# K/V layer-norm statistics summed on chip from the transposed x, and a block's rows and b1 queued ahead of its expert weights

## Chip, cores and metric

One Trainium2 chip. All 8 of its cores run the same program on different data. The time is device microseconds (us) from the first to the last instruction of the slowest core; lower is better.

## What is computed

One pre-norm transformer layer over x of 8192 tokens by D = 2048. Layer norm, linear attention with 32 heads of 64, residual; layer norm, a mixture of 8 experts with the best two per token, residual.

```python
def _layernorm(x, eps=1e-5):
    m = jnp.mean(x, axis=-1, keepdims=True); v = jnp.var(x, axis=-1, keepdims=True)
    return (x - m) / jnp.sqrt(v + eps)
# attention, on h = layernorm(x)
q = relu(proj(Wq)); k = relu(proj(Wk)); v = proj(Wv)
kv = einsum('bhsd,bhse->bhde', k, v);  qkv = einsum('bhsd,bhde->bhse', q, kv)
normalizer = clip(einsum('bhsd,bhd->bhs', q, k.sum(axis=2)), 1e-06, None)
x = x + (qkv / normalizer) @ Wo + bo
# experts, on h = layernorm(x)
top_scores, top_idx = top_k(h @ gate_w.T + gate_b + bias, 2); gates = softmax(top_scores)
x = x + sum over the two experts e of gates[e] * (silu(h @ w1[e].T + b1[e]) @ w2[e].T + b2[e])
```

## The kernel before

Each core owns 1024 tokens, for which it computes queries, attention output and experts. Keys and values need all 8192 tokens, and every core computes them all for itself, its own 1024 first. Nothing is exchanged between cores. The inputs are x as rows (`xr`) and x transposed on the host (`xt`: for each tile of 128 tokens, feature on the partition, 16 pieces `dt` of 128 features by 128 tokens), both float32.

Stages, in order:

1. **K/V.** 64 tiles of 128 tokens, in NG = 16 groups of four. For each group 32 projections run (`i` counts all 512): eight 512-column weight chunks `c` (Wk and Wv in turn), and inside each chunk the group's four tiles `t`. One projection is 16 matmuls of 128x128 by 512 columns (L865) into PSUM bank 6 or 7 in turn. ScalarE moves each bank out with relu (keys, L776) or as it is (values, L779), scaled by `rstd` of the tile. After every eight projections `kv_products` (L849, 16 matmuls of 129 columns) adds keys times values to banks 0 to 5. All bf16 weights stay in SBUF (`RW`).
2. **The layer norm of stage 1** is what the change touches. VectorE takes the statistics from the rows: each tile of `xr` comes in two pieces of 512 KB, `bn_stats` (L520, L521) and `bn_aggr` (L524) give mean and variance per token, one token per partition; ScalarE takes the root (L761), VectorE the reciprocal (L528). The projection wants the mean along the free axis, since `xt` has features on partitions. So for each group of four tiles SP writes 512 means to DRAM (`meand`, L340), waits for that (L345), and reads them back broadcast to 128 partitions (L351). For the first two groups, the core's own tokens, `rstd` goes the same way. Then VectorE subtracts the mean from `xt` (L552; for own tokens also multiplies by `rstd`, L549 and L550) into the bf16 slot `xc_slot` (eight slots) that the matmuls read as stationary operand. `xt` too comes in pieces of 512 KB, three slots for each kind. SP's queue holds in order: the eight `xr` pieces of the group, three `xt` pieces, means out, wait, means in, five `xt` pieces.
3. **Casts.** wk and wv are loaded from float32 DRAM into bf16 SBUF by GpSimd's queue at the start (L423, 8 DMAs). All other weights are cast from DRAM to DRAM by the same queue during stage 1, 56 DMAs in all; the function `pace` holds number m back until projection 32 + 7.5 m is done.
4. **Queries and attention.** The own tokens' normalized x is kept in DRAM as `xnt` and read back at the end of stage 1. For each of 16 head pairs p: `q_proj` (L886), `attend` (L898, L901), VectorE clips the normalizer at 1e-6 (L575), ScalarE inverts it by Ln and Exp (L794, L795), VectorE multiplies (L577).
5. **Output projection** (L926), second layer norm, gating, and the routing that sorts tokens into NB = 23 blocks of 128 rows of one expert each.
6. **Experts.** Block b: transpose of the gathered rows `xg` (L990), first matmuls in three chunks (L1007), + b1 on VectorE (L718), silu on ScalarE (L834), transpose, second matmuls in three chunks (L1034), + b2 (L745), times gate (L836), scatter-add to `out` (L500). Expert weights sit in one set of six buffers. GpSimd's queue issues per block b, in this order: three w1 chunks for block b+1, each when block b's matmuls have read its buffer; b1 (one buffer, after the third add of b1); three w2 chunks; the gather of rows for b+2 (L464); b2; the scatter of b. Loads whose expert is that of the block before get an index out of bounds (`widx`, `bidx`) and move nothing, so weights travel only for 7 of the 22 later blocks.

Every engine runs its program in order; waits are on semaphores counted up by the work before.

## Time and profile before

| | |
|---|---|
| median of 3 runs | 3136.45 us (3132.53 to 3156.7) |
| the profiled execution's own time | 3147.04 us |
| its span, slowest core (core 4) | 3145.5 us |
| spans of the 8 cores | 3062.6 to 3145.5 us |
| PE busy | 2619.7 us (83%) |
| DVE, ACT, POOL busy | 638.8, 516.1, 313.6 us |
| DMA moved | 439.07 MB |

The profile is of one execution, on its slowest core. PE is TensorE's matmuls, PEld its weight loads, DVE is VectorE, ACT ScalarE, POOL GpSimd, SP SyncE (it only issues DMAs); SPq and POOLq are the engines' instruction queues. q1 is the DMA queue that SP fills, q0 that of GpSimd. `<-` after an idle time names what ended it. "L865" is line 865 of the kernel before.

### The profile page before, as it was taken

The numbers are of one execution on the slowest core, as the hardware profiler recorded it, in microseconds if no ns is written. First come the engines' busy times: TensorE is split into PE (matmuls) and PEld (weight loads), VectorE is DVE, ScalarE is ACT, GpSimd is POOL, SyncE is SP. The second block draws the span as 40 slices with busy tenths as digits, with TensorE's granted clock in tenths as the row PEclk, the third lists the DMA queues.
The fourth block names the chain that finished last, engine by engine and source line by source line (L and its number), as shares of the span: only waits on it lengthen the run. The fifth ranks groups of instructions, "written<-read, shape, count | busy, mean of one in ns | idle before, by whom it ended". The sixth has DMA issues, their size and how long they took to land.

```text
span 3145.5 us, 33422 instructions; the slowest of 8 cores (3062.6 to 3145.5 us)
## 1 busy us (share of the span) xinstructions
PE 2619.7 (83%) x13329; PEld 1240.7 (39%) x13329; DVE 638.8 (20%) x1036; ACT 516.1 (16%) x698; POOL 313.6 (10%) x303
## 2 busy tenths in 40 slices
PE   0088979878969969979979889999999577877898
PEld 0034434333434434434434334444444333443444
DVE  1032020201211112012020202210235422222222
ACT  0011111111111111111111111111342111111111
POOL 1000000000000000000000000000102033333343
PEclk9999989989989989989989999999999798988999
DMA  9756989989979779897888988514223667878730
GB/s 174 118 140 109 123 142 109 157 96 132 158 113 148 117 114 156 122 144 135 114 138 98 164 105 129 151 37 159 96 102 133 211 195 225 268 177 249 217 109 1
DMA packets 111464, 439.07 MB, mean 140 GB/s; under 512 B 52336, under 2 KB 52608, under 8 KB 96464
## 3 DMA queue, kind: packets, MB, share of 16 engines
q0 software_dynamic: 36144, 238.11, 46.1%
q1 hardware_dynamic: 75168, 198.82, 26.1%
q8 instruction: 109, 1.79, 0.3%
q14 instruction: 43, 0.35, 0.1%
HBM read 719.10 MB, written 150.04 MB: 276 GB/s over the span
## 4 chain that ended last, share of the span: by engine, by line
PE 48%; DMA 42%; another core or an unknown queue 4%; DVE 4%; issue 2%; ACT 0%; SPq 0%; POOL 0%; DVEq 0%; POOLq 0%; ACTq 0%
PE PS L865 26%; DMA RM<-xr 14%; DMA RM<-xt 9%; DMA RX<-xn,RB 7%; PE PS L1034 7%; DMA RB<-meand 6%; PE PS L1007 5%; DMA meand<-mv 4%; PE PS L926 4%; PE PS L886 4%; DMA rstdd<-rstd 1%; DVE RX L552 1%; PE PS L990 1%; PE PS L849 1%
## 5 line engine op out<-in xcount | busy, mean ns | idle before, releaser
L865 PE MATMUL PS<-RW,RX 128*128 128x512 bf16 x8192 | 1806.3, 383 | 368.2 <-DVE RX L550 171.0
L865 PEld LDWEIGHTS PS<-RW,RX 128*128 128x128 bf16 x8192 | 803.5, 99 | 1343.3 <-issue 410.2
L552 DVE TENSOR_TENSOR RX<-RM,RB 128x1024 bf16<-128x1024 f32 x112 | 134.6, 1223 | 919.4 <-DMA RB<-meand 470.3
L776 ACT ACTIVATE RM<-PS,rstd 128x512 bf16<-128x512 f32 x224 | 153.9, 687 | 794.6 <-PE PS L865 794.6
L1007 PE MATMUL PS<-RW,RX 128*128 128x512 bf16 (+1 forms) x1104 | 244.6, 381 | 18.6 <-DMA RW<-w1b,RB 17.5
L779 ACT ACTIVATE RM<-PS,rstd 128x512 bf16<-128x512 f32 x224 | 153.6, 687 | 603.7 <-PE PS L865 603.7
L520 DVE BATCH_NORM_STATS2 st<-RM 128x6 f32<-128x512 f32 x128 | 88.8, 694 | 542.0 <-DMA RM<-xr 538.6
L1034 PE MATMUL PS<-RW,RM 128*128 128x512 bf16 x736 | 176.8, 396 | 3.4 <-DMA RW<-w2b,RB 3.4
L1007 PEld LDWEIGHTS PS<-RW,RX 128*128 128x128 bf16 x1104 | 111.2, 103 | 141.5 <-issue 45.5
L926 PE MATMUL PS<-RW,RX 128*128 128x512 bf16 x512 | 114.8, 383 | 0.0
L886 PE MATMUL PS<-RW 128*128 128x512 bf16 x512 | 113.0, 379 | 0.0
L1034 PEld LDWEIGHTS PS<-RW,RM 128*128 128x128 bf16 x736 | 73.0, 102 | 87.7 <-issue 17.8
L836 ACT ACTIVATE RM<-RM,RB 128x2048 f32<-128x2048 f32 x23 | 46.1, 2003 | 347.5 <-DVE RM L745 347.5
L445 POOL DMA_DIRECT2D w1b<-w x24 | 12.2, 509 | 774.4 <-PE PS L865 774.4
L521 DVE BATCH_NORM_STATS2 st<-RM 128x6 f32<-128x512 f32 x128 | 86.5, 676 | 0.0
L990 PE MATMUL PS<-cb,RX 128*128 128x128 bf16 x368 | 30.8, 250 | 64.7 <-DMA RX<-xn,RB 64.7
L718 DVE TENSOR_TENSOR RM<-PS,RM 128x512 f32<-128x512 f32 (+1 forms) x69 | 44.0, 645 | 197.9 <-PE PS L1007 120.5
L745 DVE TENSOR_TENSOR RM<-PS,RM 128x512 f32<-128x512 f32 x92 | 57.1, 683 | 129.6 <-PE PS L1034 129.6
L449 POOL DMA_DIRECT2D w2b<-w x24 | 12.2, 510 | 672.5 <-PE PS L865 672.5
L470 POOL DMA_INDIRECT RW<-w1b,RB x66 | 66.5, 1007 | 123.2 <-PE PS L1007 89.3
L886 PEld LDWEIGHTS PS<-RW 128*128 128x128 bf16 x512 | 50.1, 98 | 60.2
L926 PEld LDWEIGHTS PS<-RW,RX 128*128 128x128 bf16 x512 | 49.8, 99 | 59.3 <-issue 3.5
(132 smaller groups left out, 992.0 us busy)
## 6 DMA issues: line engine op xcount, KB each, us to landing
RM<-xr SPq DMA_DIRECT2D x128, 512.0 KB, 12.7
RM<-xt SPq DMA_DIRECT2D x128, 512.0 KB, 15.6
w1b<-w POOLq DMA_DIRECT2D x16, 2048.0 KB, 25.0
w2b<-w POOLq DMA_DIRECT2D x16, 2048.0 KB, 26.1
w1b<-w POOLq DMA_DIRECT2D x8, 1536.0 KB, 23.0
w2b<-w POOLq DMA_DIRECT2D x8, 1536.0 KB, 20.3
RW<-wk POOLq DMA_DIRECT2D x4, 2048.0 KB, 65.0
RW<-wv POOLq DMA_DIRECT2D x4, 2048.0 KB, 78.0
```

The costliest lines, as they stand in the source:

```text
L470: E.indirect_dma_start(out=dst, out_offset=None, in_=table, in_offset=bass.IndirectOffsetOnAxis(ap=ix[:, b:b + 1], axis=0), bounds_check=b ...
L520: E.bn_stats(st[:, 12 * h:12 * h + 6], row_slot(r)[:, 0:512])
L521: E.bn_stats(st[:, 12 * h + 6:12 * h + 12], row_slot(r)[:, 512:1024]).then_inc(stats_done, 1)
L552: E.tensor_tensor(dst, src, mean, ALU.subtract).then_inc(sub_done, 1)
L776: E.activation(k_slot(q, t), bank(6 + i % 2), AF.Relu, scale=scale).then_inc(proj_evac, 1)
L779: E.activation(v_slot(q, t).rearrange("p (a k) -> p a k", k=130)[:, :, 0:128], bank(6 + i % 2).rearrange("p (a k) -> p a k", k=128), AF.Id ...
L865: ins = E.matmul(bank(6 + i % 2), xc_slot(n)[:, 128 * dt:128 * dt + 128], wspace(c)[:, 512 * dt:512 * dt + 512], start=(dt == 0), stop=(dt ...
L886: ins = E.matmul(bank(o + c), wq_pair(p)[:, 128 * dt:128 * dt + 128], xnT(dt)[:, 512 * c:512 * c + 512], start=(dt == 0), stop=(dt == NDT ...
L926: ins = E.matmul(bank(bk), attnT(p)[:, 128 * t:128 * t + 128], wo_pair(p)[:, 512 * c:512 * c + 512], start=(p == 0), stop=(p == NPAIR - 1))
L990: ins = E.transpose(bank16(h)[:, 128 * u:128 * u + 128], xg(b)[:, d0:d0 + 128], ident)
L1007: ins = E.matmul(bank(c, z - a), xTb(b)[:, 128 * dt:128 * dt + 128], w1p[c][:, (z - a) * dt:(z - a) * dt + z - a], start=(dt == 0), stop=( ...
L1034: ins = E.matmul(bank(4 + c), hT[:, 128 * ht:128 * ht + 128], w2p[g][:, 2048 * (ht - h0) + 512 * c: 2048 * (ht - h0) + 512 * c + 512], sta ...
```

## The change

**Statistics from xt alone.** `xr` is no longer read in stage 1 and keeps only the own 1024 rows. `xt` comes in whole tiles of 1 MB, into two slots. For each tile VectorE sums the 16 pieces `dt` over the free axis (`reduce_sum`, 2048 to 128 per partition), splits the float32 sum in three bf16 parts (`in_parts`, five small operations), and TensorE adds over partitions by multiplying with a matrix of ones (`sums`): that leaves the total for each token in every partition, broadcast. ScalarE writes the mean from PSUM, VectorE subtracts it in place in float32, ScalarE writes the bf16 copy (`centred`, two halves) and squares in place (`squared`, two halves), VectorE sums the squares, and the next `sums` gives the variance, per token on the partition. The root is one activation; the reciprocal comes after. The `sums` of a tile stand after every eighth projection from group 1 on and use a turn of banks 6 and 7, so that one call holds the sum of x of tile m and that of squares of tile m - 1; for the first tiles they stand as the tables say. No DRAM round trip is left.

**Own tokens** are no longer multiplied by `rstd`: K and V get it at the move out of PSUM as all others do, and for queries it cancels in qkv / normalizer; the clip at 1e-6 becomes a maximum with a row `thr` = 1e-6 times the standard deviation of each token. The centred tiles are kept in DRAM as `xct`, one tile after the other, and the queries' moving operand is four strided pieces of 128 columns.

**Expert part.** GpSimd's queue takes b1 of block b+1 (now two buffers, loaded for every block through `eidx`, never out of bounds) and the gather of b+2 ahead of the w1 chunks.

```diff
+    sums_before = [(0, None), (1, 0)]
+    sums_after = {0: (2, 1), 1: (3, 2), 2: (None, 3),
+                  5: (4, None), 11: (5, 4), 18: (6, 5), 24: (7, 6)}
+    for g in range(1, NG):
+        for j in range(4):
+            n = 4 * (g + 1) + j
+            if n <= NKT:
+                sums_after[32 * g + 8 * j] = (n if n < NKT else None, n - 1)
     # sync_program
-        for g in range(NG):        # row pieces, xt pieces, means out, wait, means in
...
+        for n in range(NKT):
+            if n >= 2:
+                if n - 2 < NTT:
+                    E.wait_ge(xc_rdy, 2 * (n - 2) + 2)
+                    E.dma_start(out=xct[n - 2], in_=xc_slot(n - 2)).then_inc(xct_out, 16)
+                E.wait_ge(sq_red, n - 1)
+            E.dma_start(out=xt_slot(n), in_=xt[n]).then_inc(xt_in[n % 2], 16)
     # gpsimd_program, expert part
         for b in range(NB):
             if b + 1 < NB:
+                if b >= 1:
+                    E.wait_ge(zb_done, 3 * b)
+                load(b1_bc(b + 1), b1b, eidx, b + 1, last_exp, b1_in[(b + 1) % 2])
+                if b + 2 < NB:
+                    E.wait_ge(xT_mm, 2 * b + 2)
+                    gather(b + 2)
                 for c in range(3):
                     E.wait_ge(w1_mm, 3 * b + c + 1)
                     load(w1p[c], w1b[c], widx, b + 1, last_row, we_in[c])
-                E.wait_ge(zb_done, 3 * b + 3)
-                load(b1_bc, b1b, bidx, b + 1, last_exp, b1_in)
                 for g in range(3):
...
-            if b + 2 < NB:
-                E.wait_ge(xT_mm, 2 * b + 4 if b + 1 < NB else 0)
-                gather(b + 2)
     # vector_program
-        for g in range(NG):
-            stats_group(g)
-            sub_group(g)
+        sum_x(0)
+        for n in range(NKT):
+            if n >= 1:
+                E.wait_ge(bank_evac, std_use[n - 1])
+                E.reciprocal(rstd[:, n - 1:n], std[:, n - 1:n]).then_inc(rstd_rdy, 1)
+            E.wait_ge(bank_evac, mean_use[n])
+            xv = xt_slot(n).rearrange("p (dt k) -> p dt k", dt=NDT)
+            E.tensor_tensor(xv, xv, mean_bc(n).unsqueeze(1).to_broadcast([128, NDT, 128]),
+                            ALU.subtract).then_inc(sub_done, 1)
+            if n + 1 < NKT:
+                sum_x(n + 1)
+            E.wait_ge(sq_done, 2 * n + 2)
+            ins = E.reduce_sum(qsum, ...).then_inc(sq_red, 1)
+            E.wait_ge(sq_red, n + 1)
+            in_parts(qsum, qpart, qpart_rdy)
...
-            E.tensor_scalar_max(dn, PS[:, 2048:3072], 1e-6).then_inc(den_rdy, 1)
+            E.tensor_tensor(dn, PS[:, 2048:3072], thr, ALU.max).then_inc(den_rdy, 1)
     # scalar_program, after each bank moved out
+            if i in sums_after:
+                m, v = sums_after[i]
+                sums_out(m, v)               # mean copy, root, (own tokens) thr
+                if m is not None and i < 4:  # both halves of centred(m), squared(m)
+            for d, part in ((2, centred), (3, centred), (4, squared), (5, squared)):
+                m = sums_after[i - d][0] if i - d >= 4 and i - d in sums_after else None
+                if m is not None:
+                    part(m, d % 2)
     # tensor_program
+        def sums(m, v):
+            bk = 6 + uses[0] % 2             # waits for that bank, as a projection does
+            if m is not None:
+                E.wait_ge(xpart_rdy, m + 1)  # 3 matmuls: ones x xpart(k), 128 columns
+            if v is not None:
+                E.wait_ge(qpart_rdy, v + 1)  # 3 matmuls: qpart(k) x ones, 1 column
+                if v < NTT:                  # 3 more of 128 columns for thr
```

## Rows read from the trace of the kernel before

**Rows 1.** Stretches of core 4: start:end, length, busy us by engine, PEclk, DMA share, GB/s.
```profile
320.00:1982.00 1662.00, 1473.59 (x7313) 687.46 (x7312) 268.16 (x380) 277.63 (x420) 27.56 (x55) 0.94 0.88 130
1982.00:2225.70 243.70, 242.72 (x1231) 114.48 (x1229) 24.96 (x33) 47.03 (x70) 0.40 (x1) 1.00 0.32 99
```

**Rows 2.** Line L865, its matmuls: duration ns, first and last start.
```profile
L865 PE MATMUL PS<-RW,RX x8192: 376/379/634, 168.3 to 2223.3; 128*128 128x512 bf16 x200
```

**Rows 3.** Chain that ended last, start us, us, what: launch, a later group, full speed.
```profile
13.65 41.54 DMA RM<-xr
...
103.32 51.13 another core or an unknown queue
...
1015.63 29.51 DMA meand<-mv
1045.27 21.40 DMA RB<-meand
...
2170.95 27.63 PE PS L865 x128
2199.52 24.19 PE PS L865 x112
```

**Rows 4.** The eight weight loads of GpSimd's queue at the start (first issued at 4.7 us).
```profile
DMA to landing us min/median/max: 23.3/71.5/130.8
```

**Rows 5.** Timeline: the first matmuls of stage 1, and the end of a later eight.
```profile
168.27 6.97 PE L865 MATMUL PS<-RW,RX 128*128 128x512 bf16 x23 [168.27 <-DVE RX L550]
...
1684.11 1.10 PE L849 MATMUL PS<-RM 128*128 128x129 bf16 x16
1684.43 0.69 ACT L776 ACTIVATE RM<-PS,rstd 128x512 bf16<-128x512 f32 x1 [2.77 <-PE PS L865]
...
1685.05 15.27 PE L865 MATMUL PS<-RW,RX 128*128 128x512 bf16 x70
```

**Rows 6.** Groups by line with shapes: busy us, mean ns, idle before.
```profile
L657 DVE TENSOR_TENSOR RW<-cf,RB 128x2048 bf16<-128x2048 f32 x1 | 2.3, 2291 | 0.1
L683 DVE TENSOR_REDUCE RB<-RB 128x23 f32<-128x161 f32 x1 | 0.3, 321 | 0.1
L565 DVE TENSOR_TENSOR RM<-PS,cb 128x128 bf16<-128x128 f32 x1 | 0.3, 280 | 0.0
L794 ACT ACTIVATE RM<-RM 128x1024 f32<-128x1024 f32 x16 | 16.9, 1057 | 20.4 <-DVE RM L575 20.4
L575 DVE TENSOR_SCALAR RM<-PS 128x1024 f32<-128x1024 f32 x16 | 19.6, 1224 | 50.9 <-PE PS L901 50.9
L577 DVE TENSOR_TENSOR RX<-PS,RM 128x1024 bf16<-128x1024 f32 x16 | 19.6, 1224 | 39.7 <-ACT RM L795 39.7
```

**Rows 7.** DMA, 60 to 120 us: queue, packets, MB, share of 16 engines.
```profile
q0 software_dynamic: 599, 8.77, 88.5%
q1 hardware_dynamic: 601, 2.20, 12.4%
```

**Rows 8.** DMA, 400 to 1950 us: the same, and issues with median us to landing.
```profile
q0 software_dynamic: 3792, 98.05, 55.9%
...
RM<-xt SPq DMA_DIRECT2D x96, 512.0 KB, 16.8
...
w1b<-w POOLq DMA_DIRECT2D x16, 2048.0 KB, 25.0
```

**Rows 9.** DMA, 1100 to 1110 us, a cast under way: queue, packets, MB, share.
```profile
q0 software_dynamic: 32, 1.05, 92.5%
```

**Rows 10.** DMA, 2352 to 2362 us, tiles of `xr` in rows of 8 KB: all packets.
```profile
DMA packets 566, 4.11 MB, mean 411 GB/s; under 512 B 64, under 2 KB 64, under 8 KB 64
```

**Rows 11.** Experts: a change of expert in the chain; timeline; PE's wait for rows.
```profile
2564.90 32.34 DMA RX<-xn,RB
...
2606.92 3.24 PE PS L1007 x15
...
2549.80 1.04 POOL L470 DMA_INDIRECT RW<-w1b,RB x1 [0.30 <-issue]
...
L990 PE MATMUL PS<-cb,RX 128*128 128x128 bf16 x368 | 30.8, 250 | 64.7 <-DMA RX<-xn,RB 64.7
```

More of the change, by code:

```diff
@@ L251, in build_nc @@
     b_first = sem("b_first")
-    b1_in = sem("b1_in")
+    b1_in = [sem("b1_in%d" % i) for i in range(2)]
     b2_in = sem("b2_in")
@@ L308, in build_nc, with turn @@
     NI = NG * 32
-    def bc_count(g, i):
-        if g < 2:
-            return g + 1
-        return 2 + (g - i) // 2
+    sums_before = [(0, None), (1, 0)]
[6 more added lines that the diff above has]
+                sums_after[32 * g + 8 * j] = (n if n < NKT else None, n - 1)
+    sums_at = sorted(sums_after)
+    def turn(i):
+        return i + len(sums_before) + sum(1 for k in sums_at if k < i)
+    mean_use, std_use = {}, {}
+    for k, (m, v) in enumerate(sums_before):
+        mean_use[m], std_use[v] = k + 1, k + 1
+    for i in sums_at:
+        m, v = sums_after[i]
+        mean_use[m], std_use[v] = turn(i) + 2, turn(i) + 2
     def sync_program(E):
@@ L755, in step, with sums_out, centred, squared @@
             E.wait_ge(act_self, done[0])
-        def root(g):
-            E.wait_ge(ve_rdy, g + 1)
-            if g >= 1:
-                E.wait_ge(rstd_rdy, g)
-            E.activation(sd[:, 0:4], ve[:, 0:4], AF.Sqrt).then_inc(sd_rdy, 1)
-        E.wait_ge(vones, 1)
-        root(0)
+        uses = [0]
+        def sums_out(m, v):
+            bk = 6 + uses[0] % 2
+            uses[0] += 1
+            E.wait_ge(sum_mm, sums[0] + 1)
+            sums[0] += 1
+            if m is not None:
+                ins = E.activation(mean_bc(m), bank(bk, 128), AF.Copy, scale=1.0 / D)
+            if v is not None:
+                ins = E.activation(std[:, v:v + 1], bank(bk)[:, 128:129], AF.Sqrt, bias=eps_c,
+                                   scale=1.0 / D)
+                if v < NTT:
+                    ins = E.activation(thr[:, 128 * v:128 * v + 128], bank(bk)[:, 256:384],
+                                       AF.Sqrt, bias=teps_c, scale=1e-12 / D)
+            ins.then_inc(bank_evac, 1)
+        def centred(n, h):
+            if h == 0:
+                E.wait_ge(sub_done, n + 1)
+                if n == NTT:
+                    E.wait_ge(xct_out, 16 * NTT)
+            E.copy(xc_slot(n)[:, 1024 * h:1024 * h + 1024],
+                   xt_slot(n)[:, 1024 * h:1024 * h + 1024]).then_inc(xc_rdy, 1)
+        def squared(n, h):
+            E.wait_ge(xc_rdy, 2 * n + 2)
+            sl = xt_slot(n)[:, 1024 * h:1024 * h + 1024]
+            E.activation(sl, sl, AF.Square).then_inc(sq_done, 1)
+        E.wait_ge(const_in, 16 * 4)
+        E.wait_ge(vones, 1)
+        sums = [0]
+        for m, v in sums_before:
+            sums_out(m, v)
+            for h in range(2):
+                centred(m, h)
+            for h in range(2):
+                squared(m, h)
         for i in range(NI):
@@ L853, in kv_products @@
             ins.then_inc(kv_mm, 1)
+        uses = [0]
+        def sums(m, v):
+            bk = 6 + uses[0] % 2
+            if uses[0] >= 2:
+                E.wait_ge(bank_evac, uses[0] - 1)
+            uses[0] += 1
+            if m is not None:
+                E.wait_ge(xpart_rdy, m + 1)
+                for k in range(3):
+                    ins = E.matmul(bank(bk, 128), ones, xpart(k), start=(k == 0), stop=(k == 2),
+                                   skip_group_check=True)
+            if v is not None:
+                E.wait_ge(qpart_rdy, v + 1)
+                for k in range(3):
+                    ins = E.matmul(bank(bk)[:, 128:129], qpart(k), ones[:, 0:1],
+                                   start=(m is None and k == 0), stop=(k == 2),
+                                   skip_group_check=True)
+                if v < NTT:
+                    for k in range(3):
+                        ins = E.matmul(bank(bk)[:, 256:384], ones, qpart(k), start=False,
+                                       stop=(k == 2), skip_group_check=True)
+            ins.then_inc(sum_mm, 1)
+        for m, v in sums_before:
+            sums(m, v)
         for i in range(NI):
@@ L870, in tensor_program @@
                 kv_products(i // 8 - 1)
+            if i in sums_after:
+                m, v = sums_after[i]
+                sums(m, v)
         kv_products(4 * NG - 1)
```

214 lines of the change are left out of this document (85 added, 129 removed).

## Prediction

> **What bounds it now.** I read the stretches first, then line L865, then the chain that ended last, then the DMA queues in the stretches where something is late. Stage 1 (K/V) runs from the first matmul at 168.3 us to about 2225.7 [rows 2], two thirds of the span. At full speed a group of eight projections with its K/V products takes 28.57 us, 27.63 of it projections start to start [rows 3], so 64 of them take 1828 us. The stage takes 2057; 229 us are idle or slow PE. Until 1982, while the casts run, PE has the clock 0.94 and 1474 of 1662 us busy; after them it is never idle [rows 1]. The chain names what it waits for: once per group the means go out to DRAM (29.5 us) and come back (21.4) [rows 3], then `xt` pieces. Before the stage lie 168 us: row pieces at 14 us each (41.5 for three) behind the weight loads, then 51 us for the means' write [rows 3], while the first weight chunk is there at 4.7 + 23.3 = 28 us, the last at about 140 [rows 4].
>
> **How DMAs share.** While both queues have work, each moves about one packet for one of the other: 599 against 601 [rows 7]. A weight packet takes 0.885 x 60 x 16 / 599 = 1.42 us, and in the means' write 512 packets of 4 bytes wait for as many turns. A cast packet is 33 KB and takes 0.925 x 160 / 32 = 4.6 us [rows 9]. A cast has 64, four per engine: 18.5 us of every 26.8 (7.5 projections). A tile of `xt` in rows of 8 KB has 128 packets, eight per engine, of 0.32 us (502 packets in 10 us on 16 engines) [rows 10], the same number as a half tile now. Such a half takes 16.8 us in the median, with up to two others in front [rows 8].
>
> **The change, stage 1, steady state.** PE adds per tile three matmuls of 128 columns and three of one. The nearest row is `kv_products`, 16 in 0.94 us [rows 5], 58 ns each: 0.35 us, over 64 tiles 22 us, plus 3 x 8 for own tokens, 1.4 us. The bank turn: projection i+1 now reuses the bank of i. PE is busy 0.94 + 0.35 us with products and sums, ScalarE has that bank out 1.0 us after the products begin [rows 5], so it is covered; at i = 5, 11 and 18 there are no products and it costs 0.7 us each.
>
> The loop of one tile: VectorE subtracts 2048 elements (2.3 us, L657), sums twice 2048 (L683 gives 2.0 ns per element with overhead, L657's rate 1.1; I take 2.3 us each, upper bound 4.1), splits twice (five operations of at most 0.28 us: 1.4), together 9.7 us, at most 13.3, of 28.9 [rows 6]. ScalarE: eight evacuations of 0.69, four halves of 1.06 [rows 5, 6], mean and root 0.5: 10.3 us. Neither bounds. A second root table, if squares need another than roots, costs some 2.6 us per tile of ScalarE's 18 idle ones. What can bound is the load. Counted from the end of projection i0 (the tile's sums), squares are ready at 20.2 us (five projections 17.3, products 0.9, evacuation and half 1.8), their sum at 22.5; only then is the next slot's load issued, 6 us before the next sums. Its tile must be summed (3.7 us) and the squares' sum behind it on VectorE done (3.7 us) by 29.8. So a load may take 28.5 us once, and 28.9 - 6.0 = 22.9 on average. It has eight packets per engine; four at most meet a cast, since a cast has no more: 4 x 4.6 + 8 x 0.32 = 21 us at worst phase, 3 at best. Hidden, then, except where cast packets are slow and one cast runs into the next (casts land after 25 us, [rows 8], at a spacing of 24 or 28). I take 40 us for such stalls; bounds: 0, and 15 us at one cast in five, 150.
>
> At one place a page speaks against this. The row above counts an 8 KB row as one turn. The Trainium skill (DMA: Bandwidth & Descriptors, "SWDGE vs HWDGE vs iDMA") says that a packet is preferably at most 4096 B and is where an engine changes queues. By that rule a tile would take 16 turns. The packets counted in rows 10 do not agree. What 16 turns would do is worked out as rival A.
>
> **Stage 1, launch.** The first four tiles pass the loop one by one, before casts but behind weight loads and, from tile 2 on, behind `xct` writes in the same ring. Two halves were in by 13.65 us, others took 14 us each [rows 3]. Eight turns of 1.42 + 0.32 and the fixed part give 16 us per whole tile, 14 per `xct` write. Tile 0 is in at 12, centred at 23; tile 1 at 27. PE's projection 0 starts at about 35 us (not 168), then waits. Tile 2 lands at 58: sums at 66, projection 1. Tile 3 (behind write 1) lands at 88: sums at 96, projection 2. Tile 4 lands at 119: with its sum in front of that of tile 3's squares, sums at 126, projection 3, about 132 with the low clock after idleness (23 matmuls took 6.97 instead of 5.0 us, [rows 5]). From there 508 projections run: 508 x 3.454 + 64 x 0.94 + 22 + 1.4 + some 5 us of short waits to i = 32 = 1843. The weights are in by about 142, and chunk 7 is wanted at i = 28. The stage ends at 132 + 1843 + 40 = 2015 instead of 2226: **-211 us**. Launch bounds: 100 (turns free because the weight queue has gaps) and 170 (16 turns per tile).
>
> **Queries.** The maximum with `thr` reads PSUM and SBUF in float32; L577 has those operands and takes 1224 ns, as L575 does [rows 6]: 0. If it took longer, VectorE has 2.9 us to spare per pair before `attend` waits. The moving operand in four pieces of 128 columns: 0 if it streams as one, and at most 4 x 58 - 216 = 16 ns on 512 matmuls, 8 us. I take 0, for 256 bytes in a row lie nearer to a whole row than to single matmuls. The casts keep their pace by projections and end before the stage does.
>
> **Experts.** A block at rest takes 20.5 us. At each of seven changes of expert PE waits for the gather of b+2, which sits behind all weight chunks (32.3 us, landed 2597.2); the next block starts at 2606.9 [rows 11]. PE's waits for rows are 64.7 us in 8 pieces, one of which, 14.3, is the first block's and stays [rows 11]: 50 us at changes. With the new order the same bytes pass the same queue, so the last w2 chunk lands about when the gather did: the rows' 0.5 MB and b1 now run in front. The first chunk, issued at 2549.8 when the scatter had gone, goes out 2.6 us later (two issues of GpSimd at 1.0 plus gaps) and lands some 3.5 later. PE then waits for chunks instead; it can run w2 chunk 1 when that lands, some 3 us before the last, and finishes chunk 2 about 4.5 us after 2597: block end 2602 instead of 2607. 7 x 4.5 = **-30 us**. Bounds: 0 (chunks take all of it) and -50. b1 for the 15 further blocks is 0.36 MB each in an idle queue: 0; if not idle, 15 x 1.5 us.
>
> **Sum.** Against the execution's own 3147: -211 - 30 = -241, 2906. It lies 10.6 us above the median of the runs, so **2895**.
>
> **Rivals.** A, loads bound every tile: 16 turns, or casts back to back for longer than I think. A load of 28 to 33 us makes the loop 34 to 39 us per tile; 60 tiles of +5 to +10 take 300 to 600 us, less the casts' relief since they are paced by projections. The gain of launch and stalls is gone and the time is about 3150 to 3300. For it: the DMA engines are 88% busy as it is [rows 1]; against it: x traffic halves, and four turns per cast is a bound by count. It decides at a mean load of 28 us. This is the other side; 5%. B, the small waits add up: sums waiting 1 to 2 us for a late partner at every eighth projection, stalls at 100 to 150 us: 2960 to 3020; 24%. C, better than worked out: launch at 100, stalls under 15, experts -45: 2815 to 2850; 17%. D, the expert part gives nothing and the rest holds: 2925; inside my own range. E, within 1% of before because loads average 26 us: 4%. My forecast with D has 50%.
>
> Range 2815 to 3020. A time off by 1% (31 us) is about what a measurement of this kernel can tell from none. Faster by more than that 0.91, within 0.04, slower 0.05.
>
> **What would show it.** First matmul of stage 1 near 35 us, steady running from 100 to 170; 28.9 us per eight projections; no wait over 1 us of the projection for ScalarE after sums; landing of `xt` with a median of 10 to 18 us; stage end near 2015. In the experts PE's waits for `xn` vanish but for the first and waits for w1b and w2b grow. It would be wrong if sums wait for VectorE at each tile, if landings are above 23 us, or if a table load stands beside each square.

## The result and the profile after

| | before | after |
|---|---|---|
| median of the 3 runs that compare | 3136.45 us | 2923.88 us |
| the profiled execution's own time | 3147.04 us | 2920.28 us |
| its span, slowest core (core 4 in both) | 3145.5 us | 2918.6 us |
| spans of the 8 cores | 3062.6 to 3145.5 us | 2889.2 to 2918.6 us |
| PE busy | 2619.7 us (83%) | 2608.6 us (89%) |
| DVE, ACT busy | 638.8, 516.1 us | 1058.7, 792.0 us |
| DMA moved | 439.07 MB | 372.72 MB |

The ratio is 0.927, with a 95% interval of 0.9213 to 0.9327 (the two medians above give 0.932, inside it). Runs in which the cores of one die or both ran at a lower clock, here one of four of each kernel, are left out of all times and medians here and below; the other three of the changed kernel are 2920.28, 2923.88 and 2924.43 us. The forecast was 2895 in a range of 2815 to 3020: the time is inside, 29 us above the point.

Core 4, cut at the same places in both executions, shows where the 226.9 us of the span went (the two last rows are rounded):

| | before | after | change | forecast |
|---|---|---|---|---|
| start to first projection | 168.3 | 37.7 | -130.6 | -133 |
| first projection to the end of stage 1 | 2057.4 | 1945.3 | -112.1 | -78 |
| queries to gating (up to the first expert matmul) | 293.8 | 296 | +2 | 0 |
| expert part, to the end | 626 | 639 | +13 | -30 |

The stretches of core 4 after (start:end, length, busy us by engine, clock as a share of full speed, DMA share, GB/s), which answer to [rows 1]:

```profile
35.00:132.00 97.00, 17.09 (x71) 7.16 (x72) 37.46 (x47) 15.77 (x24) 0.00 (x0) 0.63 1.01 188
132.00:320.00 188.00, 178.25 (x894) 84.61 (x913) 75.56 (x87) 59.16 (x90) 1.51 (x3) 0.95 0.38 76
320.00:1700.00 1380.00, 1370.99 (x7044) 656.32 (x7186) 583.89 (x672) 464.45 (x671) 25.94 (x51) 1.00 0.67 109
1700.00:1983.00 283.00, 280.42 (x1422) 133.52 (x1449) 67.20 (x78) 79.27 (x114) 1.01 (x2) 1.00 0.29 77
2279.00:2906.00 627.00, 506.94 (x2665) 247.07 (x2712) 150.96 (x270) 85.08 (x92) 230.89 (x218) 0.91 0.71 188
```

From 320 us on the stage is at full speed: the clock stands at 1.00 where it was 0.94, and the 9 us that PE lacks in the long stretch are records missing from the trace (7044 matmuls beside 7186 weight loads). What is left of the stage's idleness lies ahead of 132 us, where PE runs three projections and waits for the next tile in between, at a granted clock of 0.63. The matmuls of stage 1, as in [rows 2]:

```profile
L921 PE MATMUL PS<-RW,RX x8001: 376/379/634, 37.7 to 1980.5; 128*128 128x512 bf16 x196
```

The chain that ended last (start us, us, what), where [rows 3] had the row pieces, the means' write and the means' return; first the launch, then one group of eight projections:

```profile
3.39 23.10 DMA RM<-xt
35.51 24.45 DMA RM<-xt
69.39 21.00 DMA RM<-xt
99.41 22.14 DMA RM<-xt
...
1293.76 0.94 PE PS L877 x16
1294.70 0.17 PE PS L893 x3
1294.87 0.05 PE PS L898 x3
1294.92 0.08 issue
1295.00 10.74 PE PS L921 x49
```

After the launch the chain is PE alone. L877 is `kv_products`; L893 and L898 are the new sums, six matmuls in 0.22 us. From 1295.00 the next eight begin 28.80 us later, at 1323.80. The groups of the page with the new work on VectorE, and the matmuls of the expert part and of the queries (busy us, mean ns, idle before and what ended it):

```profile
L538 DVE TENSOR_REDUCE RM<-RM 128x128 f32<-128x2048 f32 x64 | 233.5, 3648 | 472.3 <-ACT RM L771 472.3
...
L1066 PE MATMUL PS<-RW,RX 128*128 128x512 bf16 (+1 forms) x1103 | 254.4, 391 | 85.5 <-DMA RW<-w1b,RB 82.7
L521 DVE TENSOR_REDUCE RM<-RM 128x128 f32<-128x2048 f32 x64 | 233.7, 3652 | 253.1 <-DMA RM<-xt 253.1
...
L533 DVE TENSOR_TENSOR RM<-RM 128x2048 f32<-128x2048 f32 x64 | 146.7, 2292 | 14.9 <-ACT RM L751 14.3
...
L945 PE MATMUL PS<-RW 128*128 128x512 bf16 x512 | 113.0, 379 | 0.0
```

The queues from 400 to 1700 us (packets, MB, share of 16 engines; then issues with the median us to landing), beside [rows 8]: a whole tile now lands in 8.8 us (the forecast had 10 to 18), and a cast in 19.9 where it took 25.0.

```profile
q0 software_dynamic: 3602, 92.87, 53.2%
q1 hardware_dynamic: 6480, 47.19, 12.9%
...
RM<-xt SPq DMA_DIRECT2D x45, 1024.0 KB, 8.8
w1b<-w POOLq DMA_DIRECT2D x16, 2048.0 KB, 19.9
```

In the expert part the waits of PE have changed their names. The longest waits of core 4 after (engine, line, released by: us in total, times, longest), beside [rows 11]:

```profile
PE PS L1066 <- DMA RW<-w1b,RB: 82.7, 19, 9.6
...
PE PS L1093 <- DMA RW<-w2b,RB: 26.8, 10, 4.7
```

And a change of expert in the chain, from the start of GpSimd's part of the block to the block after the change:

```profile
2308.97 1.05 POOL RM L466
...
2310.32 0.96 POOL RX L460
...
2311.63 18.07 DMA RW<-w1b,RB
...
2329.95 5.59 PE PS L1066 x16
...
2336.28 33.77 DMA RW<-w1b,RB
...
2370.29 9.33 PE PS L1066 x32
```

At 2308.97 b1 is issued and at 2310.32 the rows (L460); only at 2311.63 follows the first w1 chunk, and it lands 18.07 us later. The second DMA is the striking one. The chunk issued at 2336.28 belongs to a block of the same expert, so its index is out of bounds and it moves nothing; yet it counts as landed only at 2370.05, after all that stood before it in the queue (w2 chunks, b2, the scatter, the next b1 and rows). The two blocks of a change, from the start of the last block of one expert at 2301.34 to the start of the second block of the next at 2370.29, take 69.0 us; before it was 64.6 (2542.3 to 2606.9, [rows 11]).

### The profile page after: what moved, and what is told of

Same layout as the page of the kernel before. It is cut to its first block, busy times and chain, and to the rows that moved or that the text cites. A ratio compares the mean times of both kernels' runs of the same rounds, so it can differ in the third digit from the quotient of the medians.

```text
span 2918.6 us, 35213 instructions; the slowest of 8 cores (2889.2 to 2918.6 us)
## 1 busy us (share of the span) xinstructions
PE 2608.6 (89%) x13479; PEld 1251.4 (43%) x13737; DVE 1058.7 (36%) x1437; ACT 792.0 (27%) x1074; POOL 313.4 (11%) x303
## 2 busy tenths in 40 slices
DMA packets 57268, 372.72 MB, mean 128 GB/s; under 512 B 22128, under 2 KB 22400, under 8 KB 34192
## 4 chain that ended last, share of the span: by engine, by line
PE 81%; DMA 13%; DVE 3%; issue 2%; ACT 1%; POOL 0%; DVEq 0%; POOLq 0%; SPq 0%; ACTq 0%
PE PS L921 60%; DMA RW<-w1b,RB 10%; PE PS L1066 6%; PE PS L945 4%; PE PS L1093 4%; PE PS L985 3%; DMA RM<-xt 3%; PE PS L877 2%; DVE RM L538 1%; DVE RM L521 0%; DMA RX<-xn,RB 0%; PE PS L1049 0%; PE PS L893 0%; PE PS L997 0%; ACT RM L864 0%
## 5 line engine op out<-in xcount | busy, mean ns | idle before, releaser
L921 PE MATMUL PS<-RW,RX 128*128 128x512 bf16 x8001 | 1770.2, 381 | 13.3 <-ACT RM L794 0.9
L921 PEld LDWEIGHTS PS<-RW,RX 128*128 128x128 bf16 x8192 | 799.6, 98 | 960.2 <-issue 16.0
L538 DVE TENSOR_REDUCE RM<-RM 128x128 f32<-128x2048 f32 x64 | 233.5, 3648 | 472.3 <-ACT RM L771 472.3
L794 ACT ACTIVATE RM<-PS,rstd 128x512 bf16<-128x512 f32 x256 | 176.0, 687 | 668.6 <-PE PS L921 660.5
L1066 PE MATMUL PS<-RW,RX 128*128 128x512 bf16 (+1 forms) x1103 | 254.4, 391 | 85.5 <-DMA RW<-w1b,RB 82.7
L521 DVE TENSOR_REDUCE RM<-RM 128x128 f32<-128x2048 f32 x64 | 233.7, 3652 | 253.1 <-DMA RM<-xt 253.1
L797 ACT ACTIVATE RM<-PS,rstd 128x512 bf16<-128x512 f32 x256 | 175.9, 687 | 546.2 <-PE PS L921 544.3
L1066 PEld LDWEIGHTS PS<-RW,RX 128*128 128x128 bf16 x1104 | 112.2, 104 | 218.6 <-issue 131.0
L1093 PE MATMUL PS<-RW,RM 128*128 128x512 bf16 x691 | 165.7, 394 | 30.6 <-DMA RW<-w2b,RB 26.8
L533 DVE TENSOR_TENSOR RM<-RM 128x2048 f32<-128x2048 f32 x64 | 146.7, 2292 | 14.9 <-ACT RM L751 14.3
L765 ACT CAST RX<-RM 128x1024 bf16<-128x1024 f32 x128 | 132.3, 1036 | 10.2 <-DVE RM L533 10.2
L771 ACT ACTIVATE RM<-RM 128x1024 f32<-128x1024 f32 x128 | 133.7, 1048 | 0.4
L985 PE MATMUL PS<-RW,RX 128*128 128x512 bf16 x499 | 113.1, 382 | 1.5 <-DVE RX L562 0.8
L945 PE MATMUL PS<-RW 128*128 128x512 bf16 x512 | 113.0, 379 | 0.0
L862 ACT ACTIVATE RM<-RM 128x512 bf16<-128x512 f32 (+1 forms) x69 | 40.8, 591 | 220.3 <-DVE RM L704 220.3
L893 PE MATMUL PS<-RM,cb 128*128 128x128 bf16 x192 | 21.6, 222 | 74.5 <-DVE RM L517 74.5
L441 POOL DMA_DIRECT2D w1b<-w x24 | 12.2, 510 | 650.3 <-PE PS L921 650.3
## 6 DMA issues: line engine op xcount, KB each, us to landing
w1b<-w POOLq DMA_DIRECT2D x16, 2048.0 KB, 19.9
```

Of the source, the lines that this page charges most:

```text
L521: step(E.reduce_sum(xsum, xt_slot(n).rearrange("p (dt k) -> p k dt", dt=NDT), axis=AX.X))
L533: E.tensor_tensor(xv, xv, mean_bc(n).unsqueeze(1).to_broadcast([128, NDT, 128]), ALU.subtract).then_inc(sub_done, 1)
L538: ins = E.reduce_sum(qsum, xt_slot(n).rearrange("p (dt k) -> p k dt", dt=NDT), axis=AX.X)
L765: E.copy(xc_slot(n)[:, 1024 * h:1024 * h + 1024], xt_slot(n)[:, 1024 * h:1024 * h + 1024]).then_inc(xc_rdy, 1)
L771: E.activation(sl, sl, AF.Square).then_inc(sq_done, 1)
L794: E.activation(k_slot(q, t), bank(bk), AF.Relu, scale=rstd[:, n:n + 1]).then_inc(bank_evac, 1)
```

## The experiments

The expert part is measured from the first expert matmul to the end of each core and given as the mean over the eight cores of the profiled execution. It was 624 us before and 625 after (core 4: 626 and 639). The changed kernel, run once more on another chip, had 632. Three experiments on stage 1 leave the changed kernel's expert part as it is and have 617.5 (`half_rows`), 623 (`late_xct`) and 625.6 us (`row_traffic_back`); one leaves that of the kernel before as it is and has 630 (`means_trip_out`). The same code thus spreads over 15 us, and a difference between two single executions that is no larger says little.

### What stage 1 waited for

**means_trip_out.** The kernel before, whose means (and `rstd` of the own tokens) are neither written nor read back. VectorE subtracts 0 instead, so this kernel leaves the centring out; the loads of rows and `xt`, the casts and all other work stay.

```diff
-                E.dma_start(out=meand[g].rearrange("(t p) -> p t", p=128), in_=mcol)...
-            E.wait_ge(mean_out, ...)
-            E.dma_start(out=bc(i), in_=meand[g:g + 1, :].to_broadcast([128, 512]))...
+        E.memset(bc(0), 0.0)
+        E.memset(bc(1), 1.0)
```

> The kernel before without writing means and rstd to DRAM and reading them back: VectorE subtracts 0 and, for own tokens, multiplies by 1, so that centring is left out; all row and xt loads stay. Theory T1: the round trip in SP's queue made the stalls of stage 1 and 51 us of its launch. Then the stage starts at about 105 and its idle time falls from 229 to under 50 us: end near 1980, span near 2890. Rival T2: the traffic of x (2 MB per tile) against the casts made them. Then the launch gains its 60 us and 100 us or more of stalls stay: span 3000 to 3080.

Measured: 2908.87 us. Its stretches on its slowest core:

```profile
132.00:320.00 188.00, 184.56 (x917) 86.10 (x915) 64.20 (x79) 30.65 (x53) 1.51 (x3) 1.00 0.70 154
320.00:1700.00 1380.00, 1380.00 (x6955) 650.11 (x6954) 255.80 (x361) 265.25 (x398) 26.42 (x52) 1.00 0.87 147
```

From 131.5 to 1964.2 its projections take 1833 us, where 64 groups at 28.57 us are 1828. From 320 us on PE is never idle, with the DMA engines still 87% busy and more bytes per second than before (147 GB/s against 130). The round trip of the means is the whole of what stage 1 lost once it ran; the traffic of the rows cost it nothing. In the launch it cost less than expected: the first projection starts at 131.5 us, 37 us earlier than before and not 63.

**row_traffic_back.** The changed kernel, which from tile 4 on also loads the two row pieces of every tile, as before, into a place that nobody reads.

```diff
+            if n >= 4:
+                for h in range(2):
+                    (2 * (n - 4) + h) and E.wait_ge(spare_in, 16 * (2 * (n - 4) + h))
+                    E.dma_start(out=RM[:, 4992:6016], in_=xr[128 * n:128 * n + 128,
+                                1024 * h:1024 * h + 1024]).then_inc(spare_in, 16)
...
```

> The changed kernel with the 512 KB row pieces of before loaded again by SP, two for each tile from tile 4 on, into a spare region that nobody reads, the second piece waiting for the first: the DMA traffic of before without its round trip. Theory T1: stage 1 stays within 20 us of the changed kernel, since a tile's load has 23 us. Rival T2: stalls of 100 us or more come back.

Measured: 2916.51 us. The last projection of stage 1 starts at 1981.1 us in the mean of the cores, as in the changed kernel. The stretch, and the issues from 400 to 1700 us:

```profile
320.00:1700.00 1380.00, 1379.88 (x7178) 656.00 (x7177) 583.88 (x671) 463.97 (x670) 25.94 (x51) 1.00 0.79 146
```

```profile
RM<-xr SPq DMA_DIRECT2D x91, 512.0 KB, 7.6
RM<-xt SPq DMA_DIRECT2D x45, 1024.0 KB, 11.0
w1b<-w POOLq DMA_DIRECT2D x16, 2048.0 KB, 22.0
```

With the traffic of the rows back, tiles land in 11.0 us instead of 8.8 and casts in 22.0 instead of 19.9. Neither reaches PE. The same finding from the other side: the 66 MB saved are not what made the kernel faster.

### The launch

**late_xct.** The `xct` writes leave the launch: they are issued behind the loads of tiles 5 to 8.

```diff
-                if n - 2 < NTT:
-                    E.wait_ge(xc_rdy, 2 * (n - 2) + 2)
-                    E.dma_start(out=xct[n - 2], in_=xc_slot(n - 2)).then_inc(xct_out, 16)
+            for k in {5: [0], 6: [1], 7: [2, 3], 8: [4, 5, 6, 7]}.get(n, []):
+                E.wait_ge(xc_rdy, 2 * k + 2)
+                E.dma_start(out=xct[k], in_=xc_slot(k)).then_inc(xct_out, 16)
```

> The changed kernel with the writes of centred tiles taken out of the launch: issued behind the xt loads of tiles 5 to 8 instead of in front of those of 2 to 9. Theory L (turns: a write of 128 packets ahead in the ring costs the tile its eight turns behind weight packets): landings of tiles 2, 3, 4 fall from 24.5, 21.0, 22.1 us to about 17, the fourth projection starts near 116 instead of 132.8, the stage ends 17 us earlier, total about 2907. Rival: the write costs nothing, since the engine is not full, and the stage ends within 3 us of the changed kernel.

Measured: 2907.69 and 2911.27 us. The last projection starts at 1975.4 us in the mean of the cores, where it was 1981.1: 6 us earlier, a third of what was expected. The loads of tiles 2, 3 and 4, with no write in front of them:

```profile
DMA to landing us min/median/max: 20.3/20.8/21.3
```

In the changed kernel the same three took 24.5, 21.0 and 22.1 us. A write in front costs a tile up to 4 us and not 14, since most of it runs while SP still waits for the slot: write 0 is issued at 23.6 and landed at 43.5, and tile 2 goes out at 35.5. And a tile alone behind the weight loads takes 21 us where I had worked out 16.

The packets of the two queues while tile 2 was on its way (issued at 36.1 us) show where the difference lies; first 36.1 to 40.5 us, then 40.5 to 55.8:

```profile
q0 software_dynamic: 60, 0.72, 96.2%
...
q0 software_dynamic: 144, 2.10, 82.2%
q1 hardware_dynamic: 142, 1.05, 22.2%
```

For 4.4 us the tile moves nothing (q1 has no row). Then its eight pieces for each engine take 15.3 us, one for one with the weights' as worked out, and the landing is signalled some 1.5 us after that. Tiles 3 and 4 wait 4.0 and 3.9 us for their first piece.

**half_rows.** Each tile is loaded by two DMAs, of half a row (4 KB) per partition each: the same bytes in twice as many pieces.

```diff
-            E.dma_start(out=xt_slot(n), in_=xt[n]).then_inc(xt_in[n % 2], 16)
+            for h in range(2):
+                E.dma_start(out=xt_slot(n)[:, 1024 * h:1024 * h + 1024],
+                            in_=xt[n][:, 1024 * h:1024 * h + 1024]).then_inc(xt_in[n % 2], 16)
...
-            E.wait_ge(xt_in[n % 2], 16 * (n // 2 + 1))
+            E.wait_ge(xt_in[n % 2], 32 * (n // 2 + 1))
```

> The changed kernel with each tile of xt loaded as two DMAs of 512 KB with rows of 4 KB: 16 packets per engine instead of eight. Theory (one packet, one turn): tiles 2 to 4 take 8 more turns behind weight packets of 1.4 us each, landing 11 us later each; the fourth projection starts 25 to 35 us later, near 162; from projection 4 on nothing waits, total about 2950. Rival (an 8 KB row is already two turns): launch and total as in the changed kernel.

Measured: 2933.72 us. The first projection starts at 50.8 us instead of 37.7, and the stage ends some 20 us later. That is less than the 25 to 35 expected, as only tiles 2 and 3 are slowed: the halves of tile 4, issued at 136.6 us when the weights are in, land in 5.7 us at most. After the stage nothing of the code differs; the expert part had 617.5 us in this run, within its spread, so that the total is 13 us higher and not 20. The landings of tile 2's two halves, issued at 48.6 and 48.9 us:

```profile
DMA to landing us min/median/max: 20.3/27.6/34.9
```

Half a tile now takes as long as a whole one did (20.3 us beside 20.8), and the second half 14.6 us more. So what counts behind the weights is pieces, one turn for each, and not bytes. This experiment doubles the DMAs together with the pieces. That a turn belongs to a piece and not to a whole DMA is seen in the kernel before: while a cast runs, only 32 packets of a means' write move, two for each of the 16 engines, beside 64 of the cast (shown in the section on why). The Trainium skill (DMA: Bandwidth & Descriptors, "SWDGE vs HWDGE vs iDMA") has a packet, the unit after which an engine changes queues, preferably at 4096 B or less. Had rows of 8 KB gone in two such turns already, halving them would have changed nothing; the landings disagree, and for this kernel they decide.

### The expert part

**stage1_only.** The changed kernel with the expert part's order of before.

```diff
-                if b >= 1:
-                    E.wait_ge(zb_done, 3 * b)
-                load(b1_bc(b + 1), b1b, eidx, b + 1, last_exp, b1_in[(b + 1) % 2])
-                if b + 2 < NB:
-                    E.wait_ge(xT_mm, 2 * b + 2)
-                    gather(b + 2)
                 for c in range(3):        # three w1 chunks
...
+                E.wait_ge(zb_done, 3 * b + 3)
+                load(b1_bc, b1b, bidx, b + 1, last_exp, b1_in)
                 for g in range(3):        # three w2 chunks
...
+            if b + 2 < NB:
+                E.wait_ge(xT_mm, 2 * b + 4 if b + 1 < NB else 0)
+                gather(b + 2)
```

> The changed kernel with the expert part's order of before: w1 chunks, b1 (one buffer, nothing moved within an expert), w2 chunks, rows of b+2. Theory F: the new order costs time, since at a change of expert the first w1 chunk is issued 2.7 us later (2311.6 in a block that starts at 2301.3, against 2549.8 in one that starts at 2542.2) and has 0.9 MB in front; a change costs 69 us over its two blocks instead of 64.6. Then the expert part goes from 641 back to 626 us and the total is some 15 us below the changed kernel, about 2909. Rival G: the order gains the forecast 30 us and the missing time lies elsewhere; then this kernel is some 30 us above the changed one, about 2954.

Measured: 2926.76 us, in one run. Its expert part is 634 us, against 625 and 632 of the two executions of the changed kernel. The waits of PE on its slowest core:

```profile
PE PS L1045 <- DMA RX<-xn,RB: 70.8, 8, 16.3
...
PE PS L1062 <- DMA RW<-w1b,RB: 29.0, 15, 3.1
```

**experts_only.** The mirror image: the kernel before with the new order in the expert part, nothing else.

> The kernel before with the expert part's new order alone. Theory F: expert part 10 to 20 us longer than before, stage 1 as before, total some 15 us above before (ratio 1.005, hardly to be told from the spread of before), with PE waiting for w1b some 80 us instead of 17 and for the rows no more. Rival G: 30 us below before, ratio 0.99.

Measured: a ratio to the kernel before of 0.9969 (0.9906 to 1.0032); the expert part is 621.4 us against 624.2. The interval of the ratio alone reaches to 30 us below and does not settle it; the expert parts do. With the order of before three profiled executions have 624, 630 and 634 us, a mean of 629; with the new one six have 617.5 to 632, a mean of 624. So the new order is worth about 5 us, hardly to be told from nothing, and not 30. Nor is it seen to do harm: core 4 has 639 us in the changed kernel, but 632 in its second execution and 644 with the old order (`stage1_only`). What it does is move a wait: in `experts_only` PE waits 16.3 us for rows, once, and 71.6 for w1 chunks.

**rows_after_w1.** Another order of the same queue: w1 chunks first, then rows, then b1 (in one buffer, loaded only at a change, as before), then w2 chunks.

```diff
-                if b >= 1:
-                    E.wait_ge(zb_done, 3 * b)
-                load(b1_bc(b + 1), b1b, eidx, b + 1, last_exp, b1_in[(b + 1) % 2])
-                if b + 2 < NB:
-                    E.wait_ge(xT_mm, 2 * b + 2)
-                    gather(b + 2)
                 for c in range(3):
                     E.wait_ge(w1_mm, 3 * b + c + 1)
                     load(w1p[c], w1b[c], widx, b + 1, last_row, we_in[c])
+                if b + 2 < NB:
+                    E.wait_ge(xT_mm, 2 * b + 2)
+                    gather(b + 2)
+                E.wait_ge(zb_done, 3 * b + 3)
+                load(b1_bc, b1b, bidx, b + 1, last_exp, b1_in)
```

> The changed kernel with another order at a block of the expert part: w1 chunks, rows of b+2, b1 (one buffer, only at a change of expert), w2 chunks. Mean expert part over the cores so far: 625 us with the new order, 634 with that of before, all cores in step. Theory Q (place in the queue): no issue of GpSimd and no bytes stand in front of the first chunk, the rows come before the w2 chunks, so neither order's wait is left; 3 to 5 us less per change than the new order, expert part 590 to 605, total about 2900. Rival W (the bytes of a change set its time, the order only says which wait shows): 620 to 630, total within 8 us of the changed kernel.

Measured: 2892.8 and 2895.27 us; the expert part is 603 us (592 to 613), and the stages before are unchanged. `early_tiles`, below, has the same order and 603 and 608 us in two executions; all three lie below all six with the new order. PE's waits and the chain at the same change of expert as above, on its slowest core:

```profile
PE PS L1062 <- DMA RW<-w1b,RB: 33.9, 14, 4.4
...
PE PS L1045 <- DMA RX<-xn,RB: 15.9, 1, 15.9
```

```profile
2308.87 15.05 DMA RW<-w1b,RB
...
2324.17 5.29 PE PS L1062 x16
...
2330.20 33.56 DMA RW<-w1b,RB
...
2364.01 9.28 PE PS L1062 x32
```

The first chunk leaves at 2308.87 instead of 2311.63 and needs 15.05 us instead of 18.07, so the block starts 5.8 us earlier. The rows are in time too: their only wait left is the first block's. The load that moves nothing is here as well, issued at 2330.20 and landed 33.56 us later, but all behind it is 6 us earlier: 62.7 us from block start to block start, against 69.0.

**rows_ahead_only.** The order of the change for the rows, that of before for b1: this parts the two.

```diff
-                if b >= 1:
-                    E.wait_ge(zb_done, 3 * b)
-                load(b1_bc(b + 1), b1b, eidx, b + 1, last_exp, b1_in[(b + 1) % 2])
                 if b + 2 < NB:
                     E.wait_ge(xT_mm, 2 * b + 2)
                     gather(b + 2)
                 for c in range(3):
                     E.wait_ge(w1_mm, 3 * b + c + 1)
                     load(w1p[c], w1b[c], widx, b + 1, last_row, we_in[c])
+                E.wait_ge(zb_done, 3 * b + 3)
+                load(b1_bc, b1b, bidx, b + 1, last_exp, b1_in)
```

> The changed kernel with only the rows of b+2 in front of the w1 chunks; b1 stays where it was before (one buffer, behind the w1 chunks, moved only at a change of expert). The mean expert part of the cores is 634 us with the order of before, 625 with the new one, 603 with rows and b1 between w1 and w2. Theory Q (what stands in front of the first chunk delays it, in issues and bytes): half of what stood there is gone, 1.3 us of issue and 0.36 MB at each block; expert part 610 to 618. If b1 costs nothing, it stays at 625; then it is the rows alone.

Measured: 2903.82 us, expert part 611.6 us.

```profile
PE PS L1062 <- DMA RW<-w1b,RB: 56.2, 16, 7.9
```

b1 in the new place and loaded for every block costs 20 us against the execution of the changed kernel on the same chip (632), and 6 to 14 against the four others, on other chips. The rows ahead of w1 instead of behind it cost 4 us against `early_tiles` on the same chip (608) and 9 against the two executions on another (603). Both lie within the spread between two executions: that the two together cost some 20 us is shown, how they share it rests on this one execution. PE's waits for DMA in the expert part, b1's through ScalarE included, go the same way in the three orders behind the new stage 1; the kernel before doesn't fit in, with a sum of 120 and 624 us. Each row is from the slowest core of its run:

| order | rows | w1 | w2 | through ScalarE (b1) | sum | expert part, mean |
|---|---|---|---|---|---|---|
| before | 64.7 | 17.5 | 3.4 | 34.7 | 120 | 624 |
| before's, with the new stage 1 | 70.8 | 29.0 | 1.2 | 32.3 | 133 | 634 |
| the change | 16.4 | 82.7 | 30.8 | 1.9 | 132 | 625, 632 |
| rows ahead, b1 as before | 16.7 | 56.2 | 15.1 | 30.0 | 118 | 612 |
| w1, rows, b1, w2 | 15.9 | 33.9 | 13.4 | 44.7 | 108 | 603 |

### A version that beats both

**early_tiles.** `rows_after_w1` and `late_xct` together, and tiles 2 and 3 are loaded at the start, into the upper half of `RX` (slots 4 to 7 of the centred tiles, which tile 4 is the first to need), so that the launch doesn't wait for slots.

```diff
+        if n in (2, 3):
+            return RX[:].bitcast(F32)[:, 4096 + 2048 * (n - 2):4096 + 2048 * (n - 2) + 2048]
...
-                E.wait_ge(sq_red, n - 1)
+            if n >= 4:
+                E.wait_ge(sq_red, n - 3 if n < 6 else n - 1)
```

> Three edits on the changed kernel: order of rows_after_w1, writes of late_xct, and tiles 2 and 3 loaded at the very start into the upper half of RX (free until tile 4 is centred), tile 4 and 5 issued two tiles earlier. Theory: tiles 2 and 3 land near 41 and 56 us, tile 4 near 71, the fourth projection starts near 83 instead of 132.8; 50 us less in the launch, then 13.8 us per weight chunk against landings every 16, which end at 140: chunk 7 is wanted at 170, no wait. Total 2850 to 2875 with the expert part of rows_after_w1. Rival: the weights' landings are pushed out by x and bind, total near 2890.

Measured: 2852.31 us in the median, 0.9254 (0.9199 to 0.9309) of the kernel before on that chip, inside the 2850 to 2875 expected. The fourth projection starts at 85.5 us (expected: 83). Repeated beside the changed kernel on another chip:

> The changed kernel itself, as the measure for the two others on the same chip. Expert part 625 us in the mean of the cores, last projection near 1981, span near 2915.

> The best version once more beside the changed kernel: stage 1 ends 48 us and the expert part 22 us earlier; span near 2848, ratio to the changed kernel 0.976.

Measured there, on the same chip: the changed kernel 2924.39 us (2919.16 to 2925.03), 0.9314 (0.9242 to 0.9385) of before; this version 2858.7 (2858.06 to 2863.36), 0.9114 (0.9044 to 0.9184). So 65.7 us, or 2.2%, below the changed kernel. The kernel before differed more between chips (medians of 3090, 3136, 3140 and 3149 us) than the changed one (2923.88 and 2924.39) and this version (2852.31 and 2858.7). Its stretches of the launch and its projections:

```profile
35.00:132.00 97.00, 59.89 (x258) 26.44 (x264) 53.22 (x64) 27.09 (x43) 0.00 (x0) 0.79 1.00 187
```

```profile
L924 PE MATMUL PS<-RW,RX x8001: 376/379/634, 38.5 to 1935.7; 128*128 128x512 bf16 x196
```

PE is busy for 59.9 us of the 97 ahead of 132, instead of 17.1, and the stage ends 45 to 49 us earlier (1935.7 beside 1980.5 for the last matmul).

## Why the prediction was right, and where it was wrong

**What bounded stage 1** was read rightly from the chain: the means' trip. `means_trip_out` shows it, `row_traffic_back` rules out the saved traffic. Why the trip is long was not read rightly. The sentence "in the means' write 512 packets of 4 bytes wait for as many turns" does not hold in the trace of before. The packets from 1015.6 us, where one group's means are issued, to 1033, while a cast runs, and then from 1033 to 1039:

```profile
q0 software_dynamic: 64, 2.10, 108.7%
q1 hardware_dynamic: 32, 0.00, 0.3%
...
q1 hardware_dynamic: 496, 0.00, 4.9%
```

32 of the small packets go while 64 of the cast do; all the others follow within 6 us. Of the 29.5 us some 17 are waiting for what the other queue has in hand, and the last 6 pass between the packets and the landing. In the launch it is the same: three `xt` pieces were issued ahead of the means, and of the packets under 512 bytes between 103.3 and 154.5 us 69 move before 126 us and 1243 after it, when the weights are all but in (q0 moves 3.22 MB before, 0.12 MB after).

**Launch: right in its sum, with two errors that cancel.** First projection at 37.7 us (forecast 35), tiles 2, 3 and 4 in at 60.0, 90.4 and 121.6 (58, 88, 119), steady running from 132.8 (132). But "16 us per whole tile, 14 per xct write" was wrong in both halves: 21 us and up to 4. The write was added to the load behind it, though it runs while that load is still held back by its slot. The turns were worked out rightly, 14 us and measured 15.3 in `late_xct`; the term that was too small is the fixed part, 2 us, where 4 us pass before the first piece and 1.5 behind the last. That such a tile needs eight turns and no more (rival A needed 16) is borne out by `half_rows`.

**Steady running: right.** 28.80 us per eight (forecast 28.92; the sums take 0.22 to 0.24 us instead of 0.35). The banks' turn costs nothing that the trace shows. The sum over 2048 elements takes 3.65 us where I took 2.3 under an upper bound of 4.1 (both worked out from [rows 6]): VectorE has 583.89 / 1380 x 28.8 = 12.2 us of work per tile instead of 9.7, hidden in 28.8. ScalarE needed no second table: the one load at 17.48 us serves squares, copies and roots.

**The mis-sized term is "I take 40 us for such stalls".** From 320 us on it measured none. From 132.8 us the stage takes 1850 us beside 1843 worked out for it, 7 us more, with the clock at 0.95 up to 320 us; two waits of `sums` for VectorE, 3.8 us at 171 us and 2.9 at 225, are the short ones that the sum had at 5 us. A load may take 22.9 us on average and takes 8.8 in the median; the longest, 24.5, is in the launch. The case that the 40 us were for, one cast running into the next, needed casts that land after 25 us at a spacing of 24 or 28; they land after 19.9, and at the 22.0 of `row_traffic_back` there is no stall either. So the stage ends 32 us earlier than forecast, at 1983 instead of 2015.

**Queries: right.** The strided moving operand and the `thr` row cost nothing; L945 has 113.0 us at 379 ns.

**The step that failed is "7 x 4.5 = -30 us" for the experts.** The new order is worth about 5 us in the mean of the cores, and at the change of expert in the chain its two blocks take 69.0 us, not some 60. Three terms were wrong in it:
- "b1 for the 15 further blocks is 0.36 MB each in an idle queue: 0". It stands ahead of the first chunk and, loaded for every block, the queue is not idle where it counts. Together with its place it costs 20 us on the same chip, 6 to 20 over all executions; which part is place and which is the further loads was not separated.
- The rows ahead of w1 delay the first chunk by their own transfer. That costs 4 to 9 us against the place behind w1, where the rows still are in time. I had seen that "PE then waits for chunks instead", but counted only the end of the last chunk and not the start of the block, whose first matmuls wait for the first one.
- The next block's chunk that moves nothing has to wait for all that is queued before it (33.8 us), and PE waits 9.6 us for it; the sum had the next block start when the last w2 chunk is used up.

At the change in the chain, before, 23.1 us pass from the start of the old expert's last block to the new expert's first matmul, and 41.5 from there to the next block. In the changed kernel it is 28.6 and 40.3, in `rows_after_w1` 22.9 and 39.8. So nearly all that the order costs or gives back lies ahead of the first chunk.

**The sum.** For the profiled execution 2906 was worked out and 2920.28 measured. The misses are -32 us in stage 1, +43 in core 4's expert part (+13 instead of -30) and +2 between them, so +13 (14 before rounding): two steps that missed on either side. Of the 43 some 30 are the gain that did not come; the other 13 are core 4's own, as the mean of the cores went from 624 to 625. The other 15 of the 29 us to the median come from going over to medians: I took off 10.6 us, as the execution of before lay above its median, while that of after lies 3.6 below. The time is that of rival D (2925, the expert part gives nothing), but half by chance, since D held the 40 us of stalls too.

**Still open:** whether the expert part with before's order takes longer behind the new stage 1 (634 us) than behind the old one (624). In `stage1_only` all cores reach it within 5 us of each other (2277 to 2282), in the kernel before within 88 (2432 to 2520). In `means_trip_out`, the kernel before without the means' trip, they also come within 5 us (2259 to 2264), and it takes 630. That would fit cores that disturb each other when in step, but the differences are no larger than the spread of the same code, and the new order shows only 3 us of it (621.4 out of step, 624.6 in step in the mean of five).

## What to carry to other kernels

A DRAM round trip of a few small values beside a busy queue can cost tens of microseconds per use (here 29.5 out and 21.4 back), most of it behind what the other queue has in hand; the sums on TensorE that leave the result where it is needed cost a fifth of a microsecond of PE, and, with all that belongs to them, some 7 us more of VectorE and 5 of ScalarE per tile, which had the time. When an order in a queue is changed, price the first transfer that its reader waits for, not only the last, and put nothing in front of it that is not needed sooner; a load wanted a block later goes between the groups. The bytes saved were worth nothing here, since the chain held no wait for them.

## What the runs showed of the hardware

- A load whose indices are out of bounds moves nothing, yet it landed in its queue's order: 33.77 us after its issue, behind real transfers (33.56 in `rows_after_w1`).
- Two queues took turns on the engines piece by piece, 142 packets of q1 for 144 of the weights while a tile came in (`late_xct`), but the first piece of a tile moved only 4 us after its issue. While a cast ran, 32 of 512 packets of 4 bytes moved beside 64 of the cast, and the others in the 6 us behind it (kernel before).
- A tile of 1 MB in rows of 8 KB landed in 20.3 to 21.3 us behind the weight loads; in rows of 4 KB it took 34.9. The 8 extra pieces per engine cost 14 us, 1.8 each, the size of the 1.42 + 0.32 us for a turn worked out from [rows 7, 10].
- Summing 2048 float32 elements to 128 took 3.65 us, 1.78 ns per element, where the subtraction over the same tile took 2.29 us, 1.12 ns per element.
- A moving operand in four pieces of 128 columns streams as fast as one whole row of 512: 379 ns in both kernels.
